# The last head group's output projection in whole tiles of 512 tokens, where it was two halves of 256

**Profile.** How to read it: one execution, slowest core, us unless ns; L and a number is a source line. 1 busy time by engine, 2 the same in 40 slices (tenths; PEclk the granted TensorE clock), 3 DMA queues, 4 the chain that set the end, 5 groups by cost and what they waited for, 6 DMA issues and landing times.

```text
span 2868.6 us, 42104 instructions
## 1 busy us (share of the span) xinstructions
PE 2826.9 (99%) x13792; PEld 2366.1 (82%) x13792; DVE 1688.1 (59%) x3395; ACT 1246.6 (43%) x2498; POOL 506.1 (18%) x676
## 2 busy tenths in 40 slices
PE   6999999999999999999999999999999999999999
PEld 4888888888888888888888888888888888888887
DVE  4566666664456666666445666666544666666654
ACT  2444444442244444444225444444422544444532
POOL 0222222210022222221002222222000322222200
PEclk8999999999999999999999999999999999999999
DMA  6222222223312222222332222222323122222232
GB/s 210 74 81 76 77 80 80 78 84 130 143 67 80 80 80 77 84 75 98 125 130 73 79 76 85 82 80 73 118 96 141 67 83 85 80 80 73 70 113 96
DMA packets 83936, 262.71 MB, mean 92 GB/s; under 512 B 17000, under 2 KB 17512, under 8 KB 83304
## 3 DMA queue, kind: packets, MB, share of 16 engines
q1 hardware_dynamic: 72896, 234.21, 23.4%
q10 hardware_dynamic: 10944, 27.27, 2.7%
HBM read 253.06 MB, written 10.49 MB: 92 GB/s over the span
## 4 chain that ended last, share of the span: by engine, by line
PE 69%; issue 27%; POOL 2%; DVE 1%; ACT 1%; ACTq 0%; POOLq 0%; DVEq 0%
PE mm L390 19%; PE mm L391 19%; PE mm L392 19%; PE ptb L493 3%; PE ob L390 2%; PE ob L392 2%; PE ob L391 2%; POOL turn L901 2%; PE sc L396 1%; PE sc L397 1%; PE ptb L511 0%; DVE probs L984 0%; ACT probs L698 0%; PE ptb L391 0%; PE ptb L392 0%
## 5 line engine op out<-in xcount | busy, mean ns | idle before, releaser
L390 PE MATMUL mm<-hid,w_sb 128*128 128x512 f32 x1728 | 689.2, 399 | 0.0
L392 PE MATMUL mm<-hid,w_sb 128*128 128x512 f32 x1728 | 674.9, 391 | 0.0
L391 PE MATMUL mm<-hid,w_sb 128*128 128x512 f32 x1728 | 673.6, 390 | 0.0
L923 DVE TENSOR_TENSOR w_sb<-w_raw_sb,w_sb 128x1024 fp32r<-128x1024 f32 x427 | 545.4, 1281 | 66.5 <-ACT w_sb L662 66.0
L662 ACT CAST w_sb<-w_raw_sb 128x1024 fp32r<-128x1024 f32 x427 | 446.8, 1051 | 262.5 <-PE mm L392 208.7
L390 PE MATMUL mm<-wide,w_sb 128*128 128x512 f32 (+1 forms) x1464 | 549.4, 375 | 0.0
L901 POOL TENSOR_TENSOR turn<-turn,swap 128x512 f32<-128x512 f32 x160 | 276.4, 1727 | 1533.3 <-DVE swap L931 1533.3
L391 PE MATMUL mm<-wide,w_sb 128*128 128x512 f32 (+1 forms) x1464 | 545.4, 373 | 0.0
L392 PE MATMUL mm<-wide,w_sb 128*128 128x512 f32 (+1 forms) x1464 | 543.0, 371 | 0.0
L392 PEld LDWEIGHTS mm<-hid,w_sb 128*128 128x128 f32 x1728 | 324.3, 188 | 70.3
L391 PEld LDWEIGHTS mm<-hid,w_sb 128*128 128x128 f32 x1728 | 325.2, 188 | 63.3
(11 more groups left out here) (247 smaller groups left out, 3366.0 us busy)
## 6 DMA issues: line engine op xcount, KB each, us to landing
w_raw_sb<-stream SPq DMA_DIRECT2D x437, 512.0 KB, 3.2
acc<-x ACTq DMA_DIRECT2D x4, 2048.0 KB, 8.5
out<-acc ACTq DMA_DIRECT2D x32, 256.0 KB, 2.4
probs<-x ACTq DMA_DIRECT2D x15, 256.0 KB, 5.0
swap<-x ACTq DMA_DIRECT2D x10, 256.0 KB, 3.4
turn<-x ACTq DMA_DIRECT2D x10, 256.0 KB, 4.8
w_raw_sb<-gathered_b SPq DMA_DIRECT2D x4, 384.0 KB, 3.3
v_raw<-x ACTq DMA_DIRECT2D x5, 256.0 KB, 4.9
```

Of the source, the lines that this page charges most:

```text
L390: nc.tensor.matmul(bank, w_hi_ap, x_hi_ap, start=start, stop=False, skip_group_check=True)
L391: nc.tensor.matmul(bank, w_hi_ap, x_lo_ap, start=False, stop=False, skip_group_check=True)
L392: return nc.tensor.matmul(bank, w_lo_ap, x_hi_ap, start=False, stop=stop, skip_group_check=True)
L923: nc.vector.tensor_tensor(lo, w_raw_sb[:, s, :], f(hi), ALU.subtract).then_inc(w_lo[s], 1)
```

**Timings so far.**

| | before |
|---|---|
| time, median of 3 runs | 2868.67 us (2868.15 to 2869.66) |
| the profiled execution: span | 2868.6 us |
| TensorE matmul busy (PE) | 2826.9 us, 99% |
| TensorE weight load busy (PEld) | 2366.1 us, 82% |
| VectorE busy (DVE) | 1688.1 us, 59% |
| ScalarE busy (ACT) | 1246.6 us, 43% |
| chain that ended last | PE 69%, issue 27%, POOL 2%, DVE 1%, ACT 1% |
| PE idle before the first matmul of an `attend` | 7.0 us in all, 12 times |

**Task.**

```python
x = x + attn(cond(x, itok_B_0_7))           # x: 8 samples x 256 tokens x 1024
x = x + ffn(cond2(x, itok_B_0_23))
# attn, per sample: 32 query heads and 8 key/value heads of 128, rope, causal softmax
attn_output = jnp.einsum('bsd,hd->bsh', out, Wo)        # out: 256 x 4096, Wo: 1024 x 4096
# cond2: x @ W.T + b, plus a rank-16 adapter of each sample's own
```

**Modification.** The halves are gone: the output projection of the last group runs once over 512 tokens, after all six `attend` calls, where it ran over the first sample's 256 tokens (two of those tiles between `attend` 3, 4 and 5) and then over the second's. The adds to `acc` and the two writes of `hid` have 512 columns and there are half as many of each; the counts of the semaphores follow.

```diff
@@ -62,9 +62,9 @@
 
 COUNTS = {
 
-    "mm_ready":   (14, 14, 32, 1),
+    "mm_ready":   (14, 14, 24, 1),
     "mm_hi":      (8, 0, 8, 0),
-    "mm_read":    (14, 14, 32, 2),
+    "mm_read":    (14, 14, 24, 2),
     "s_ready":    (10, 8, 1, 0),
     "s_read":     (10, 8, 1, 1),
     "ptb_ready":  (3, 7, 8, 0),
...
@@ -85,8 +85,8 @@
     "rope_lo":    (5, 5, 0, 1),
     "x_hi":       (0, 0, 8, 8),
     "x_lo":       (0, 0, 8, 8),
-    "x1_hi":      (0, 0, 16, 0),
-    "x1_lo":      (0, 0, 16, 0),
+    "x1_hi":      (0, 0, 8, 0),
+    "x1_lo":      (0, 0, 8, 0),
     "shift_ready": (1, 0, 1, 0),
     "gate_exp":   (1, 0, 1, 0),
     "gate_step":  (12, 0, 15, 0),
...
@@ -599,31 +599,23 @@
                         turn_v(sec, 5, 6)
 
             def last_group(sec):
-                def first_sample(i):
-                    project(sec, i, i, i // 2, tokens=slice(0, SEQ))
-
                 turn_probs(sec, 0, two_banks=True)
                 turn_probs(sec, 1, two_banks=True)
                 for i in range(4):
                     attend(sec, i)
                     turn_probs(sec, i + 2, two_banks=True)
-                pe.wait_ge(o_read, sec.value("o_read", 2))
-                first_sample(0)
                 attend(sec, 4)
-                first_sample(1)
                 attend(sec, 5)
-                for i in range(2, KT):
-                    first_sample(i)
                 pe.wait_ge(o_read, sec.value("o_read", 4))
                 for i in range(KT):
-                    project(sec, i, KT + i, i // 2, tokens=slice(SEQ, CHUNK))
+                    project(sec, i, i, i // 2)
 
             def cond2(sec):
                 pe.wait_ge(o_read, sec.value("o_read", 3))
                 slot = sec.slot(4)
                 tile_ready(sec, 4)
                 for kt in range(KT):
-                    pe.wait_ge(x1_lo, sec.value("x1_lo", KT + kt + 1))
+                    pe.wait_ge(x1_lo, sec.value("x1_lo", kt + 1))
 
                     both = w_sb[:, slot, 0, kt * 2 * OWN:kt * 2 * OWN + P]
                     nc.tensor.matmul(ob[:, 0, :], both, hid_src(0, kt), start=kt == 0, stop=False,
...
@@ -804,10 +796,7 @@
                 nc.scalar.copy(own_a(s, "hi"), own_a(s, "raw")).then_inc(w_hi[s], 1)
                 for i in range(KT):
                     act.wait_ge(mm_read, sec.value("mm_read", i + 1))
-                    nc.scalar.copy(hid[:, 0, i, 0:SEQ], acc[:, i, 0:SEQ]).then_inc(x1_hi, 1)
-                for i in range(KT):
-                    act.wait_ge(mm_read, sec.value("mm_read", KT + i + 1))
-                    nc.scalar.copy(hid[:, 0, i, SEQ:CHUNK], acc[:, i, SEQ:CHUNK]).then_inc(x1_hi, 1)
+                    nc.scalar.copy(hid[:, 0, i, :], acc[:, i, :]).then_inc(x1_hi, 1)
                     if i == KT - 3:
                         split_hi(sec, 6)
                 split_hi(sec, 7)
...
@@ -1227,33 +1216,24 @@
                     probs_lo(sec, i, (ptb, ptb1)[i % 2])
                     if i in (2, 3, 4):
                         write_o_lo(sec, i - 2)
-                add_projection(sec, 0, 0, slice(0, SEQ))
-                add_projection(sec, 1, 0, slice(0, SEQ))
                 write_o_lo(sec, 3)
-                add_projection(sec, 2, 0, slice(0, SEQ))
                 s = sec.slot(4)
                 dve.wait_ge(w_hi[s], sec.round(4))
                 nc.vector.tensor_tensor(own_a(s, "lo"), own_a(s, "raw"), f(own_a(s, "hi")), ALU.subtract
                                         ).then_inc(w_lo[s], 1)
-                for i in range(3, KT):
-                    add_projection(sec, i, 0, slice(0, SEQ))
-                    write_x1_lo(sec, i - 3, 0)
-                for i in range(KT - 3, KT):
-                    write_x1_lo(sec, i, 0)
                 for i in range(KT):
-                    add_projection(sec, i, KT, slice(SEQ, CHUNK))
+                    add_projection(sec, i, 0)
                     if i >= 1:
-                        write_x1_lo(sec, i - 1, 1)
+                        write_x1_lo(sec, i - 1)
                     if i == KT - 3:
                         split_lo(sec, 6)
-                write_x1_lo(sec, KT - 1, 1)
+                write_x1_lo(sec, KT - 1)
                 split_lo(sec, 7)
                 split_lo(sec, 8)
 
-            def write_x1_lo(sec, i, b):
-                tokens = slice(b * SEQ, (b + 1) * SEQ)
-                dve.wait_ge(x1_hi, sec.value("x1_hi", b * KT + i + 1))
-                nc.vector.tensor_tensor(hid[:, 1, i, tokens], acc[:, i, tokens], f(hid[:, 0, i, tokens]), ALU.subtract
+            def write_x1_lo(sec, i):
+                dve.wait_ge(x1_hi, sec.value("x1_hi", i + 1))
+                nc.vector.tensor_tensor(hid[:, 1, i, :], acc[:, i, :], f(hid[:, 0, i, :]), ALU.subtract
                                         ).then_inc(x1_lo, 1)
 
             def cond2(sec):
```

More of the change, by code:

```diff
@@ L633, in cond2 @@
                 last.then_inc(o_ready, 1)
-                base_and_lora(sec, 16, 6, 5, hid_src, 1, own_lora, 4, {})
+                base_and_lora(sec, 8, 6, 5, hid_src, 1, own_lora, 4, {})
             def ffn(sec):
                 pe.wait_ge(o_read, sec.value("o_read", 4))
-                linear(sec, ob[:, 1, :], 14, y1, ready=lambda kt: pe.wait_ge(mm_read, sec.value("mm_read", 16 + kt + 1))
+                linear(sec, ob[:, 1, :], 14, y1, ready=lambda kt: pe.wait_ge(mm_read, sec.value("mm_read", 8 + kt + 1))
                        ).then_inc(o_ready, 1)
@@ L641, in ffn @@
                 logits(sec, 1, sc[:, 0, :], y1)
-                base_and_lora(sec, 24, 16, 15, y1, 2, lora, 6, {(0, 4): lambda: turn_logits(sec, 1, 6),
+                base_and_lora(sec, 16, 16, 15, y1, 2, lora, 6, {(0, 4): lambda: turn_logits(sec, 1, 6),
                                                                 (2, 0): lambda: turn_gates(sec, 7)})
@@ L826, in cond2 @@
                 for i in range(KT):
-                    act.wait_ge(mm_ready, sec.value("mm_ready", 16 + i + 1))
+                    act.wait_ge(mm_ready, sec.value("mm_ready", 8 + i + 1))
                     nc.scalar.activation(y1(0, i), lin_bank(i), ACT.Identity, bias=bia[:, B_2 + i:B_2 + i + 1]
@@ L844, in ffn @@
                 for i in range(KT):
-                    act.wait_ge(mm_ready, sec.value("mm_ready", 24 + i + 1))
+                    act.wait_ge(mm_ready, sec.value("mm_ready", 16 + i + 1))
                     if i == 0:
@@ L853, in ffn @@
                         write_x_hi(sec.c + 1, 3)
-                    act.wait_ge(mm_read, sec.value("mm_read", 24 + i + 1))
+                    act.wait_ge(mm_read, sec.value("mm_read", 16 + i + 1))
                     act.dma_start(out[bass.ds(sec.c, 1), :, i, :].rearrange("c p t -> p (c t)"), acc[:, i, :]
@@ L1303, in ffn @@
                 for i in range(KT):
-                    dve.wait_ge(mm_ready, sec.value("mm_ready", 24 + i + 1))
+                    dve.wait_ge(mm_ready, sec.value("mm_ready", 16 + i + 1))
                     nc.vector.scalar_tensor_tensor(out=acc[:, i, :], in0=lin_bank(i),
```

**Outcome.** The edit hardly moved the run time (+0.27%).

| | before | after |
|---|---|---|
| time, median | 2868.94 us of 8 (2868.15 to 2869.77) | 2877.06 us of 8 (2876.26 to 2877.37) |
| ratio | | 1.0027, 95% interval 1.0017 to 1.0037 |
| span of the profiled execution | 2868.6 us | 2875.5 us (its time: 2877.37 us) |
| TensorE matmul busy | 2826.9 us | 2824.9 us |

The span of an execution and its time are not the same: in each of the eight executions after, the time is 1.8 to 1.9 us longer. The profiled execution of before therefore was not one within 0.1 us of the median; its span of 2868.6 us is above all 24 spans listed further down for that kernel (2866.5 to 2868.1 us).

A forecast was written before the change was run, and what follows sets the result against it. The prediction took TensorE, which never waits in this stretch, as the bound. Per chunk, 2.7 us of waits against 1.1 us saved gave about 1.55 us more, 6.2 us in four chunks: 2874.8 us, range 2872.0 to 2877.0.

The forecast's parts named there:

- The saving of the wide matmuls: Last group's output projection: 96 matmuls of 512 columns cost 22.0 us against 23.1 for the halves, 1.1 us less per chunk.
- The waits that open once the halves no longer fill the time: TensorE ahead of attend 4 (near 608.1), attend 5 (near 609.35) and the projection (near 611.7): 2.7 us lost per chunk.
- the step from the end of VectorE's low part (610.63) to the first matmul (610.86): Ahead of the projection: less than 0.1 us put in between the output's split and TensorE's start near 611.7.
- nothing is added behind the projection: Projection's end: cond2's last tiles come 2.7 us or more after the projection's last; add and splits take about 2.0 to 2.3.
- The sum per chunk: Way to cond2's first matmul: 611.7 plus 22.0 is 633.7 against 632.13, 1.55 us later per chunk.
- the start of the projection: First chunk, TensorE after attend 5 and the split of its output: projection starts near 611.7 us.
- The step that failed: Sum over the projection: wide matmuls priced at 0.229 us between starts throughout, with no term for a slower clock.
- The direction: Whole kernel: slower, by 0.21%; chances 0.59 slower, 0.38 within 0.2%, 0.03 faster.

**Why the time rose by 8.1 us, and which step of the prediction was short.**

The main cause: the halves of the first sample's projection were what TensorE did while ScalarE and VectorE split the attention's results, and a tile over both samples can't start before the second sample's output is split. With the halves kept and only this order changed, the kernel took 2882.0 us against 2869.3, and each chunk's way to cond2 grew by 2.85 us. The width works the other way: with half of the feature tiles whole and the halves still filling the waits, the kernel took 2866.45 us, 0.6 us less per chunk, so 1.2 for all tiles. Net 1.6 us in each of four chunks is 6.4 us. The other 1.6 us is TensorE's clock: in the profiled execution it fell to half for 3.4 us behind the waits of one chunk.

Point by point:

- The saving of the wide matmuls, forecast at 1.1 us per chunk, was 1.2: right. A matmul of 512 columns costs 0.227 us and two of 256 cost 0.240.
- The waits that open once the halves no longer fill the time, ahead of attend 4, attend 5 and the projection: they were forecast to start the projection 4.6 us after the last transposes, and it started 4.7 us after them. The two attend waits are 0.38 and 0.22 us, the one ahead of the projection 1.57. Right; what was short is the step from the end of VectorE's low part (610.63) to the first matmul (610.86), 0.23 us where less than 0.1 was put in.
- That nothing is added behind the projection: right. In the first chunk cond2's last feature tile is read at 635.92 us, and its low part was there at 635.01.
- The sum per chunk, forecast at 1.55 us, was 1.60. It came that close in part by luck: the start of the projection was put 0.14 us too early and the wide matmuls 0.1 us too dear (22.0 us for 21.89), and the two nearly cancel. That the fastest of 16 executions took 2874.84 us, where 2874.8 was forecast for the median, is luck too: four chunks of 1.6 us on the median before, 2868.94 us, are 2875.3.
- The step that failed: the sum priced every matmul at full speed, as before, and had no term for what the waits do to TensorE's clock. In one chunk of the profiled execution the granted clock fell to half for about 3.4 us behind the wait of 1.57 us, and matmuls of 512 columns started 0.43 us apart instead of 0.23, which made that chunk 1.6 us longer than the others. With the wait filled by six matmuls that nobody uses the projection started no earlier, but the median span fell from 2875.2 to 2873.4 us, so most executions pay this about once. The median came to 2877.06 us, 2.3 us above the forecast 2874.8 and 0.06 above the 2877.0 that closed its range: about 1.6 of the 2.3 are the clock, 0.2 the four chunks, 0.3 that before itself had a median of 2868.94 us over eight executions, where the forecast started from 2868.67 over three, and 0.2 stay unexplained. The direction and the mechanism of the waits held; the term for the clock, 1.6 us or more, was missing.

That filling the wait takes 1.8 us off is shown by the spans of 11 and 16 executions; that those 1.8 us are the stretch at half clock is worked out from its price in one profile, 1.6 us, and from the granted clock, 0.997 in all eleven and lower in half of the sixteen. In which chunk the clock falls and why now and then an execution has no fall stays open: two profiles of the same kernel, with the same waits, showed one fall and none.

**What to carry to other kernels.**

When an engine is never idle in a stretch, the instructions with the worst rate may still be the ones to keep: ask what each of them covers. Here the narrow matmuls cost 0.013 us more per pair and hid 2.85 us of another engine's latency per chunk. Half of the wide tiles, put where nothing waits for them, were worth 2.8 us; all of them, put behind a wait, cost 8.1 us. And where a change opens waits on TensorE of a microsecond or two in a row, put the clock on the bill as well: look at the granted clock behind them, in more than one profile.

**What the runs showed of the hardware.**

- The granted clock can fall behind waits far shorter than the stretch that it then costs: waits of 0.38, 0.22 and 1.57 us within some 4 us, 2.1 us of matmuls among them, and then about 3.4 us at 1.2 GHz. Whether it falls differs between executions of the same kernel (2873.0 us of span in one, 2875.5 in another). The kernel before shows it too, in its start: waits of 0.79, 0.99 and 1.18 us within 5 us, then a mean clock of 0.57 over four us.
- A matmul has a fixed part beside its columns: 0.120 us at 256 and 0.227 at 512 leave 0.107 for 256 columns, which is 2.4 GHz, and 0.013 us beside. By the Trainium skill, page "TensorE: Matmul & The Clock Gate", section "Back-to-back issue gap", the isolated gap is N / 2.4 + 2.5 ns, an estimate of 0.216 us at 512; here, with a weight load ahead of each matmul, it is 0.227, and the measurement decides.
- After a wait the second matmul starts 0.33 us after the first instead of 0.23 (610.86 and 611.19). The wait isn't needed for it: the kernel before has 0.32 us behind transposes, with no wait (606.35 and 606.67). So a wait adds this 0.1 us only where the order had no such step already. Timeline of PE before:

```profile
605.89 0.60 PE L493 MATMUL ptb<-cst,probs 128*128 128x128 f32 x4
606.35 0.49 PE L390 MATMUL ob<-p_t,v_tok 128*128 128x512 f32 x1
606.67 0.39 PE L391 MATMUL ob<-p_t,v_tok 128*128 128x512 f32 x1
```
